# Half 1's keys a step earlier, their stack before unit 1's shift, half 1's maxima from step 17

### What does this kernel compute?

```python
q = apply_rope((x @ Wq.T).reshape(b, t, 16, 8).transpose(0, 2, 1, 3))
latent = layernorm(x @ Wdkv.T, ln_g, ln_b)
k = apply_rope((latent @ Wuk.T).reshape(b, t, 16, 8).transpose(0, 2, 1, 3))
v = (latent @ Wuv.T).reshape(b, t, 16, 8).transpose(0, 2, 1, 3)
scores = jnp.einsum('bhqd,bhkd->bhqk', q, k) / np.sqrt(8)
scores = jnp.where(causal, scores, -jnp.inf)
attn = jax.nn.softmax(scores, axis=-1)
out = jnp.einsum('bhqk,bhkd->bhqd', attn, v)
```

### Which lines change?

In ScalarE's set-up program the key parts (`split(1)`) come before the scaling of x_all. The step lists of the half 1 set-up on TensorE and ScalarE have smaller numbers. SyncE stacks the keys of half 1 after one shift instead of two, so unit 1's shift is issued after that stack. The TensorE schedule lets half 1's maxima begin at step 17 instead of 22. VectorE's place for the key rotation is worked out from `PE_SETUP1[1]`, so it moves from after the third to after the first maximum of unit 2.

```diff
                                          scale=lat_g[:, 0:1]).then_inc(latT_ready, 1)
                     yield
+                    yield from split(1)
                     for t in range(G):
...
                     yield
-                    yield from split(1)
                     act.wait_ge(v_done, i + 1)
...
-TURN_LAG, BACK, PACE, LEAD, HALF_AT = 4, 1, 2.2, 2000, 22
+TURN_LAG, BACK, PACE, LEAD, HALF_AT = 4, 1, 2.2, 2000, 17
...
-PE_SETUP1 = (3, 5, 8)
+PE_SETUP1 = (2, 4, 7)
...
-ACT_SETUP1 = (1, 3, 5, 8, 9, 12, 16)
+ACT_SETUP1 = (1, 3, 5, 7, 8, 12, 14)
...
-SP_AT = (1, 2)
+SP_AT = (1, 1)
```

### What did one profiled run look like?

How to read it: one execution, slowest core, us unless ns; L and a number is a source line. 1 busy time by engine, 2 the same in 40 slices (tenths; PEclk the granted TensorE clock), 3 DMA queues, 4 the chain that set the end, 5 groups by cost and what they waited for, 6 DMA issues and landing times.

```text
span 404.5 us, 5989 instructions; the slowest of 8 cores (394.2 to 404.5 us)
## 1 busy us (share of the span) xinstructions
PE 350.3 (87%) x2267; PEld 201.9 (50%) x2267; DVE 260.7 (64%) x733; ACT 164.9 (41%) x331; POOL 44.5 (11%) x35
## 2 busy tenths in 40 slices
PE   0879779799779297999999989989999999989993
PEld 0235447457445143453434433432567867858963
DVE  0298958977744947799999991424155472455566
ACT  1487661014001226555554647948522024205150
POOL 8525232016000202000000000000000000000000
PEclk9969999897769779999999999988999999999997
DMA  6920000016480353400000000000000000000000
GB/s 179 315 83 0 2 1 2 0 41 172 139 222 1 117 118 117 120 1 2 3 1 2 1 2 1 2 2 2 2 0 2 0 2 0 2 1 2 0 2 26
DMA packets 12075, 17.02 MB, mean 42 GB/s; under 512 B 1040, under 2 KB 10896, under 8 KB 11664
## 3 DMA queue, kind: packets, MB, share of 16 engines
q1 hardware_dynamic: 11904, 16.17, 14.1%
q10 hardware_dynamic: 144, 0.48, 0.4%
HBM read 11.60 MB, written 4.98 MB: 41 GB/s over the span
## 4 chain that ended last, share of the span: by engine, by line
PE 62%; DVE 23%; DMA 5%; ACT 4%; issue 4%; POOL 1%; SPq 0%; DVEq 0%; ACTq 0%
DVE neg L1190 12%; PE front_psum L683 7%; PE front_psum L1505 7%; PE front_psum L1514 7%; PE front_psum L707 6%; PE front_psum L461 5%; PE front_psum L629 5%; PE front_psum L467 2%; DVE shared L1029 2%; DMA mamba_in_constants<-in_mamba_in 2%; DMA k_parts<-xbc 2%; DMA kst<-k_parts 1%; ACT shared L904 1%; PE front_psum L474 1%; PE front_psum L711 1%
## 5 line engine op out<-in xcount | busy, mean ns | idle before, releaser
L904 ACT ACTIVATE shared<-front_psum 128x512 f32<-128x512 f32 (+3 forms) x192 | 81.7, 497 | 64.4 <-PE front_psum L711 45.8
L1190 DVE TENSOR_REDUCE neg<-front_psum 128x1 f32<-128x512 f32 (+3 forms) x152 | 92.5, 655 | 23.9 <-PE front_psum L632 21.1
L683 PE MATMUL front_psum<-shared,vst 128*32 128x512 f32 (+3 forms) x384 | 41.8, 508 | 0.0
L629 PE MATMUL front_psum<-kst,late_queries 128*128 128x512 bf16 (+3 forms) x128 | 37.7, 343 | 1.2 <-DVE neg L1190 0.6
L461 PE MATMUL front_psum<-latent_bf_constants 128*128 128x384 bf16 x187 | 36.7, 346 | 0.0
L707 PE MATMUL front_psum<-late_queries,kst 128*128 128x512 bf16 (+3 forms) x128 | 34.9, 356 | 0.9
L629 PE MATMUL front_psum<-kst,qst 128*128 128x128 bf16 (+3 forms) x64 | 19.4, 346 | 13.5 <-DVE neg L1190 8.3
L1505 PEld LDWEIGHTS front_psum<-moe_late_constants,qst 128*128 128x128 f32 x256 | 29.4, 192 | 2.9 <-issue 2.7
L1505 PE MATMUL front_psum<-moe_late_constants,qst 128*128 128x128 f32 x256 | 29.8, 275 | 0.0
L1514 PE MATMUL front_psum<-ta,moe_constants 128*128 128x512 f32 x64 | 29.8, 596 | 0.0
L632 PE MATMUL front_psum<-latent_bf_constants 128*128 128x128 bf16 x128 | 26.1, 231 | 0.0
(11 more groups left out here) (388 smaller groups left out, 546.0 us busy)
## 6 DMA issues: line engine op xcount, KB each, us to landing
q_parts<-xbc SPq DMA_DIRECT2D x6, 384.0 KB, 2.6
k_parts<-xbc SPq DMA_DIRECT2D x6, 384.0 KB, 4.7
kst<-k_parts SPq DMA_DIRECT2D x4, 432.0 KB
latent_constants<-in_latent SPq DMA_DIRECT2D x1, 1377.5 KB, 13.5
moe_constants<-in_moe SPq DMA_DIRECT2D x1, 1358.5 KB, 16.2
moe_late_constants<-in_moe_late SPq DMA_DIRECT2D x1, 1024.0 KB, 13.1
qst<-q_parts SPq DMA_DIRECT2D x2, 432.0 KB
late_queries<-q_parts SPq DMA_DIRECT2D x2, 432.0 KB
```

The lines of the kernel that those rows point to most:

```text
L629: last = nc.tensor.matmul(out, qst[hf][:, e, pair, t * P:(t + 1) * P], kst[:, e, pair, part * 512:part * 512 + width], start=True, stop=no ...
L683: last = nc.tensor.matmul(ps[32 * c:32 * c + 32, ACC, q0:512], vst[:, j, 4 * g + c, :], pt[:, u % 2, c, q0:512], start=(j == 0), stop=(m = ...
L904: nc.scalar.activation(pt[:, u % 2, c, q0:512], ps[:, bank, q0:512], ACT.Exp, scale=float(AD) ** -0.5).then_inc(exp_done, 1)
L1190: nc.vector.tensor_reduce(neg[:, n % 2, part, at:at + (heads - 1) * G + 1:G], ps[:, max_uses[u][0], 0:heads * width].rearrange("p (c w) -> ...
```

### How long did it take before?

| | |
|---|---|
| median of 3 runs | 409.6 us (409.5 to 417.14) |
| profiled execution | 406.44 us |
| its span, slowest core | 404.5 us (cores 394.2 to 404.5) |
| TensorE busy | 350.3 us (87%) |
| VectorE busy | 260.7 us (64%) |
| ScalarE busy | 164.9 us (41%) |
| chain that ended last | PE 62%, DVE 23%, DMA 5%, ACT 4%, issue 4% |

### What was predicted before the run?

VectorE was taken to set the pace where the change acts, its filled holes saving time one for one. The sum was 409.6 - 2.5 (holes) + 3 (ScalarE's order) + 2.5 (shift) = 412.6 us, between 406.5 and 418.

### What happened to the run time?

The edit cost 2.5% of the run time.

The changed kernel takes 419.9 us (418.94 to 420.5), the kernel before in the same session 409.55 us. The ratio is 1.0251 with a 95% interval of 1.021 to 1.0291: 10.3 us slower.

The account below looks back on a forecast made before the run.

Parts of the forecast that it names:

- both new orders hold up unit 1's first score product: ScalarE's early key copy and SyncE's shift behind the key loads delay that product: plus 3 and plus 2.5 us.
- the shift lands near 166 us and adds 2.5 us: SyncE: unit 1's shift waits behind the key loads' data; another 3 us, counted nearly full, 2.5 in the sum.
- The step up to its issue: SyncE: the key loads, issued from 162.32 us for 1.83 us before, go out about 160.5, the shift behind them.
- ScalarE's early key copy holds the exponentials and costs 3 us: ScalarE set-up: first key copy precedes two softmax exponentials; product slips from 159.54 to about 162.5 us, plus 3 us.
- the early maxima of half 1 fill VectorE's holes and give 2.5 us: Half 1 set-up: maxima from step 17 fill VectorE's hole at 172.21 us, 1.4 us, and smaller ones, about 1 us.
- 5.5 us of delay and 2.5 us of gain: Whole sum: plus 3 us from ScalarE's order, plus 2.5 from the shift, minus 2.5 from VectorE's filled holes.

### Why was the prediction right in its direction and wrong in its size?

- **Said: slower, since both new orders hold up unit 1's first score product. Right.** That product came 10.5 us later (170.06 us against 159.54). The main cause of the 10.3 us is this delay, and two orders make it, each alone enough. With the shift's new place on SyncE alone, one number of the diff, the kernel takes 419.77 us against 408.42; with ScalarE's new order and step list alone 419.43 against 409.05; with both put back and the rest kept 410.4 us. In the changed kernel the shift is what the product waits for last, on all eight cores: the 4 KB are issued only after the key parts have landed and the four key loads are out, and take 6.9 us from there.
- **Said: the shift lands near 166 us and adds 2.5 us. Mis-sized.** It landed at 170.0 us. The step up to its issue was right: the loads left at 160.51 us (forecast 160.5) and the shift right behind them, at 162.38 us. The mechanism, waiting behind the loads' data, was right too; moving the shift ahead of the loads and nothing else brought 419.9 down to 414.95 us, with no core waiting for it. What was mis-sized is the time that this data takes. The forecast left less than 4 us from the shift's issue to its landing, and it took 7.6 us. In the kernel before the same loads, issued from 162.32 us, kept the DMA engines busy until just before 170 us, some 7.5 us, which moved ahead by 1.8 us already gives 168 us. The Trainium skill, "DMA: Bandwidth & Descriptors", section "Queues, rings and completion order", says that each DMA engine consumes the descriptors of a ring in order, and that the signal of a transfer's completion lands only after every earlier write of that DMA engine. The 6.9 us here, and 6.73 us with SyncE's order alone, agree.
- **Said: ScalarE's early key copy holds the exponentials and costs 3 us. Right in kind, mis-sized.** Alone it took the kernel from 409.05 to 419.43 us (ratio 1.0256, 1.0106 to 1.0406) and unit 1's first score product 8 to 9 us later. ScalarE stood 7.16 us at the copy and TensorE 3.15 and 1.54 us for ScalarE.
With ScalarE's order alone, two waits of 4.7 us in all became 8 to 9 us at unit 1's first score product. TensorE's busy time over the whole span, 14.5 us more on the slowest core, is no measure of this: 7.4 us of it lie in the first 100 us, where the change does nothing and that core was granted 0.83 instead of 0.93.
- **Left out: the rotation's new place.** VectorE now does it after the first maximum of unit 2, and TensorE waits 2.16 us for a bank of the maxima meanwhile. With ScalarE's and SyncE's orders put back that wait is still there (2.22 us) and unit 1's first score product comes up to 4 us late, though the kernel takes only 410.4 us. With step 17 alone that product is not late, so the delay comes with TensorE's step list.
- **Said: the early maxima of half 1 fill VectorE's holes and give 2.5 us. Failed.** This step had the wrong sign. With step 17 alone VectorE works as much in the ten microseconds around the first half 1 maximum as before (7.83 against 7.87 us) and ends its last maximum as late, and the TensorE work from there to the end of the expert layer's front grows from 26.5 to 28.0 us on every core, since products of its own were pushed behind. That is a loss of 1.5 us where 2.5 us of gain stood in the sum. The kernel took 413.97 us against 409.05 (ratio 1.0143, 1.0049 to 1.0236), but in the profiled execution only one core was that slow, and it lost some 7 us late in the span at a granted clock of 0.57, which nothing ties to step 17.
- **The sum.** Forecast were 5.5 us of delay and 2.5 us of gain; the profiled cores had 10.5 us of delay, some 2 us more by the last maximum and 1.5 us behind it. The misses on the delay and on the gain, 5 and 4 us, are together more than the 7.3 us between 412.6 and 419.9 us, as the slowest core's median moved by less than most cores of the profiled execution: the slowest core before had lost time of its own, late in its span.
- **The losses overlap and do not add.** Each of the two orders alone costs about 10 to 11 us, both together 10.3. The product waits for the later of its shift and its turn on TensorE. With ScalarE's order put back alone the kernel is even slower, 424.87 us, because the keys are ready later and the shift hangs on them; with both orders put back it takes 410.4 us.
- What stays open: how the 4.5 us between 414.95 us (shift ahead of the loads) and 410.4 us (both orders put back) divide into ScalarE's hold and the slower clock. No run kept the clock up through the hold.

### What carries over to other kernels?

Before a small transfer that an engine waits for is put behind large ones of the same queue, add up all that it then hangs on: the waits of the issuing engine, its issue time, and the data ahead of it, read from the trace as the time until the DMA engines fall idle. A cast or copy moved up in an in-order engine is worth its early result only if nothing ready stands behind it while it waits for its input. Where two holds lie on the same instruction, undoing one gives back less than it costs alone, and both must go for the full gain. As the half-clock stretches here show, an idle TensorE should be priced with the slower work that can follow it. And where the metric is the slowest core, compare all cores: one of them can carry a loss of its own that the edit did not make.

### What did the runs show of the hardware that was not expected?

A transfer of 4 KB took 6.7 to 6.9 us from the end of its issue to its landing behind four loads of the same queue, and landed just after the DMA engines had fallen idle. Issued ahead of the loads it left no wait at all.

The lower clock outlasts the wait ahead of it. In the run with ScalarE's order alone, core 5, TensorE was busy 1.57 us of five at the full clock, and the clock was 0.50 and 0.51 in the ten microseconds from 155 us, though TensorE was busy 3.80 and 4.87 us of five by then.

The slowest core hides part of a change. In the profiled executions of the kernel before and the changed kernel core 1 went from 401.4 to 417.4 us, 16 us, while the slowest core went only from 404.5 to 417.4. The slowest core before had lost time elsewhere, with a granted clock of 0.66 from 270 to 280 us. Six of the eight cores after (0 to 5) also show a granted clock of 0.81 over whole windows ahead of the change, as from 120 to 125 us. Every core before had 0.99 or 1.00 in this window. The set-up from the transposes to the latent's norm took 0.8 us longer on the cores that showed it (14.0 against 13.2 us), which is none of the change's doing. Cores 6 and 7 did not show it and lost as much at unit 1's first score product as the others.
